# Layer 0's two normalisations on ScalarE (scale and bias per token) in place of VectorE

**Profiler page.** One profiled execution on the slowest core, in us unless ns is written; L12 is line 12 of the kernel. 1 busy time (PEld: TensorE's weight loads), 2 busy tenths in 40 slices (PEclk: granted clock), 3 DMA queues, 4 the chain that ended last, 5 costly groups with the idle time before them and its releaser, 6 DMA issues.

```text
span 445.0 us, 6566 instructions
## 1 busy us (share of the span) xinstructions
PE 401.5 (90%) x1971; PEld 184.4 (41%) x1971; DVE 330.9 (74%) x709; ACT 243.0 (55%) x432; POOL 89.8 (20%) x82
## 2 busy tenths in 40 slices
PE   8198998989985899999988999998999998989986
PEld 4045647474473523433522334542343542233334
DVE  4955897989746798676778877788887777888223
ACT  1014253431543116777665787666788657667742
POOL 2950313113035101043101125101024300000000
PEclk9789899999997999999998999999999999999999
DMA  8910000000056401036611026632024552000101
GB/s 244 380 66 2 0 25 0 24 1 1 1 177 178 145 24 50 2 119 192 193 46 28 1 74 184 195 100 74 1 71 135 179 162 73 1 1 1 49 0 47
DMA packets 25768, 36.08 MB, mean 81 GB/s; under 512 B 2120, under 2 KB 21000, under 8 KB 25744
## 3 DMA queue, kind: packets, MB, share of 16 engines
q1 hardware_dynamic: 25744, 35.79, 25.7%
HBM read 20.96 MB, written 14.69 MB: 80 GB/s over the span
## 4 chain that ended last, share of the span: by engine, by line
PE 62%; DVE 20%; issue 7%; ACT 6%; POOL 3%; DMA 1%; SPq 0%; DVEq 0%; ACTq 0%; POOLq 0%
PE ps L1381 12%; PE ps L1205 12%; PE ps L1365 9%; PE ps L1336 9%; DVE row_max L990 8%; PE ps L1191 4%; PE ps L1199 3%; DVE stats L802 2%; PE ps L1176 2%; PE ps L1251 2%; ACT probs L658 2%; POOL rstd L473 2%; PE ps L1395 1%; DVE xn_in L825 1%; DVE xn_mid L825 1%
## 5 line engine op out<-in xcount | busy, mean ns | idle before, releaser
L990 DVE TENSOR_REDUCE row_max<-ps 128x1 f32<-128x512 f32 x256 | 167.5, 686 | 45.0 <-PE ps L1336 44.2
L658 ACT ACTIVATE probs<-ps 128x512 f32<-128x512 f32 x256 | 142.3, 595 | 64.0 <-PE ps L1365 63.3
L1336 PE MATMUL ps<-k_stack,q_stack 99*128 99x512 bf16 x256 | 98.5, 385 | 7.5 <-DVE row_max L990 5.7
L1365 PE MATMUL ps<-q_stack,k_stack 101*128 101x512 bf16 x256 | 96.5, 383 | 5.0 <-ACT probs L658 5.0
L1381 PE MATMUL ps<-probs,v 128*32 128x512 f32 x512 | 70.9, 612 | 0.0
L1365 PEld LDWEIGHTS ps<-q_stack,k_stack 101*128 101x128 bf16 x256 | 24.5, 97 | 66.2 <-ACT probs L658 36.2
L1336 PEld LDWEIGHTS ps<-k_stack,q_stack 99*128 99x128 bf16 x256 | 25.0, 98 | 55.7 <-DVE row_max L990 38.3
L471 POOL TENSOR_TENSOR var_eps<-mean_var,eps_col 128x4 f32<-128x4 f32 x15 | 3.0, 199 | 193.3 <-DVE mean_var L809 193.3
L1205 PE MATMUL ps<-w_out,tanh_h 128*128 128x256 f32 x128 | 30.6, 380 | 0.2
L1114 PE MATMUL ps<-zeros 128*128 128x512 bf16 x87 | 27.7, 416 | 1.2 <-DVE zeros L749 1.2
L1205 PE MATMUL ps<-w_qv,xn_t 128*128 128x512 f32 x64 | 28.8, 592 | 0.0
(11 more groups left out here) (135 smaller groups left out, 519.0 us busy)
## 6 DMA issues: line engine op xcount, KB each, us to landing
scratch<-qk_part SPq DMA_DIRECT2D x16, 384.0 KB, 3.2
q_stack<-scratch SPq DMA_DIRECT2D x16, 384.0 KB
k_stack<-scratch SPq DMA_DIRECT2D x16, 384.0 KB
scratch<-qk_part SPq DMA_DIRECT2D x16, 256.0 KB, 2.5
scratch<-qk_part SPq DMA_DIRECT2D x16, 128.0 KB, 1.8
x<-in_x SPq DMA_DIRECT2D x1, 1536.0 KB, 13.6
out<-x SPq DMA_DIRECT2D x3, 512.0 KB, 3.2
mask_wide<-in_mask_BxSx_fk SPq DMA_DIRECT2D x4, 256.0 KB, 3.2
```

The source lines that it names most:

```text
L658: nc.scalar.activation(probs[:, s % PROBS, hh, :], ps[:, SCORES + u % 3, :], ACT.Exp).then_inc(probs_ready.sem, 1)
L990: nc.vector.tensor_reduce(row_max[:, g, n, m:m + 1], ps[:, MAXIMA + i % 2, :], AX.X, ALU.max).then_inc(a_read.sem, 1)
L1336: mm(ps[:, MAXIMA + i % 2, :], q_stack[0:K_MAX, h, n * P:(n + 1) * P], k_stack[0:K_MAX, h, :], start=True, stop=True).then_inc(a_ps.sem, 1)
L1365: mm(ps[:, SCORES + u % 3, :], k_stack[0:K_EXP, g * HG + hh, m * P:(m + 1) * P], q_stack[0:K_EXP, g * HG + hh, :], start=True, stop=True). ...
```

**Starting point.**

- median of three runs: 446.41 us
- span of the profiled execution: 445.0 us
- TensorE matmul busy: 401.5 us (90%)
- VectorE busy: 330.9 us (74%)
- ScalarE busy: 243.0 us (55%)
- GpSimd busy: 89.8 us (20%)
- chain that ended last, by engine: PE 62%, DVE 20%, issue 7%, ACT 6%, POOL 3%

**Reference program.**

```python
xn = _ln(x, ln_w, ln_b)                      # first normalisation
q = softmax((xn @ Wq + bq) per head, over features)
k = softmax((xn @ Wk + bk + mask) per head, over tokens)
v = (xn @ Wv + bv) * src_mask
y = q @ (k^T v)                              # per head
hh = _ln(y, ln2_w, ln2_b) * (1 + scale) + shift   # second normalisation
x = x + silu(hh) @ W_out + b_out
# _ln(x) = (x - mean) * (var + eps) ** -0.5 * w + b
```

**Patch.** For the normalisations 0 and 1 (layer 0), GpSimd also makes -mean and `shift0` = -mean * rstd, two more small operations, and signals after the second. ScalarE writes `xn` = Identity(x * rstd + shift0), one activation for each tile, and VectorE writes it no more. In ScalarE's stream the first normalisation stands between `b_take` and the copies of the transposed `xn`, the second behind `a_exp_k`; for the last batch it stands at step 3 of the first turn of layer 1, ahead of the copies that this step reads from TensorE. Waits are added where the small buffers are used again.

```diff
--- before.py
+++ after.py
@@ -116,6 +116,9 @@
         mean_var = [sb(f"mean_var{i}", [P, NT, 2]) for i in range(2)]
         var_eps = [sb(f"var_eps{i}", [P, NT]) for i in range(2)]
         rstd = [sb(f"rstd{i}", [P, NT]) for i in range(2)]
+        minus_mean = [sb(f"minus_mean{i}", [P, NT]) for i in range(2)]
+        minus_one = sb("minus_one", [P, NT])
+        shift0 = [sb(f"shift{i}", [P, NT]) for i in range(2)]
         spare = sb("spare", [P, 8])
         film_now = sb("film_now", [P, 2 * KT])
         mask_now = sb("mask_now", [P, NT])
@@ -245,9 +248,9 @@
         norm_y = counted("norm_y", G)
         dve_post = counted("dve_post", 2)
         mask_now_ready = counted("mask_now_ready", 1)
-        pool_norm = [counted(f"pool_norm{i}", 1) for i in range(4)]
-
-        SETUP_POOL = 6
+        pool_norm = [counted(f"pool_norm{i}", 2 if i < 2 else 1) for i in range(4)]
+
+        SETUP_POOL = 7
         STEPS = G * NT
 
         tail = {name: sem(f"tail_{name}") for name in ("sum", "stats", "var", "rstd", "xn", "tp", "half", "tanh", "silu", "out", "x")}
@@ -445,6 +448,7 @@
                 pool.wait_ge(s_setup_pool, k0[0])
 
             link(nc.gpsimd.memset(minus_half[:, :], -0.5))
+            link(nc.gpsimd.memset(minus_one[:, :], -1.0))
             link(nc.gpsimd.memset(eps_col[:, :], EPS))
 
             def clear():
@@ -468,9 +472,19 @@
 
                 m = i % 2
                 pool.wait_ge(stats_ready[i].sem, stats_ready[i].at(b, 1))
+                if i < 2 and not first(b):
+                    pool.wait_ge(xn_ready[i].sem, xn_ready[i].at(b - 1, NT))
+                if i >= 2 and first(b):
+                    pool.wait_ge(xn_ready[m].sem, xn_ready[m].at(B - 1, NT))
                 nc.gpsimd.tensor_tensor(var_eps[m][:, :], mean_var[m][:, :, 1], eps_col[:, :], ALU.add).then_inc(pool_norm[i].sem, 1)
                 pool.wait_ge(pool_norm[i].sem, pool_norm[i].at(b, 1))
-                nc.gpsimd.tensor_tensor(rstd[m][:, :], var_eps[m][:, :], minus_half[:, :], ALU.pow).then_inc(rstd_ready[i].sem, 1)
+                if i >= 2:
+                    nc.gpsimd.tensor_tensor(rstd[m][:, :], var_eps[m][:, :], minus_half[:, :], ALU.pow).then_inc(rstd_ready[i].sem, 1)
+                    return
+                nc.gpsimd.tensor_tensor(minus_mean[m][:, :], mean_var[m][:, :, 0], minus_one[:, :], ALU.mult)
+                nc.gpsimd.tensor_tensor(rstd[m][:, :], var_eps[m][:, :], minus_half[:, :], ALU.pow).then_inc(pool_norm[i].sem, 1)
+                pool.wait_ge(pool_norm[i].sem, pool_norm[i].at(b, 2))
+                nc.gpsimd.tensor_tensor(shift0[m][:, :], minus_mean[m][:, :], rstd[m][:, :], ALU.mult).then_inc(rstd_ready[i].sem, 1)
 
             def plus_bias(layer, b):
 
@@ -546,6 +560,13 @@
                 act.wait_ge(tp_ready[2 * layer].sem, tp_ready[2 * layer].at(b, f + 1))
                 nc.scalar.copy(xn_t[layer][:, f, :], ps[:, bank, :]).then_inc(xnt_ready[layer].sem, 1)
 
+            def norm_apply(i, b, src):
+
+                act.wait_ge(rstd_ready[i].sem, rstd_ready[i].at(b, 1))
+                for n in range(NT):
+                    nc.scalar.activation(xn[i][:, n, :], src[:, n, :], ACT.Identity, bias=shift0[i][:, n:n + 1],
+                                         scale=rstd[i][:, n:n + 1]).then_inc(xn_ready[i].sem, 1)
+
             def modulate(layer, b, f, bank):
 
                 act.wait_ge(tp_ready[2 * layer + 1].sem, tp_ready[2 * layer + 1].at(b, f + 1))
@@ -608,6 +629,7 @@
                 tanh(0, b)
 
             def stage_a(b):
+                norm_apply(0, b, tokens_of(b))
                 take_xn(b)
                 a_exp_k(b)
 
@@ -621,8 +643,10 @@
 
             def both(b, early=False):
                 b_take(b, 4, 2)
+                norm_apply(0, b + 1, tokens_of(b + 1))
                 take_xn(b + 1)
                 a_exp_k(b + 1)
+                norm_apply(1, b, y)
                 if early:
                     take_xn_t(1, 0, 0, EARLY_BANK)
                 modulated(b, (4, 6) if early else (4, 5))
@@ -643,6 +667,8 @@
             def last_b(s):
                 if s == TURN_AT:
                     b_take(B - 1, 0, 2)
+                if s == NORM_AT:
+                    norm_apply(1, B - 1, y)
                 if s == XN_AT:
                     modulated(B - 1, (0, 1))
 
@@ -804,6 +830,10 @@
             def mean_and_variance(i, b):
 
                 m = i % 2
+                if i < 2 and not first(b):
+                    dve.wait_ge(rstd_ready[i].sem, rstd_ready[i].at(b - 1, 1))
+                if i >= 2 and first(b):
+                    dve.wait_ge(rstd_ready[m].sem, rstd_ready[m].at(B - 1, 1))
                 nc.vector.tensor_copy(spare[:, i:i + 1], stats[m][:, 0, 0:1])
                 for n in range(NT):
                     last = nc.vector.bn_aggr(mean_var[m][:, n, :], stats[m][:, n, :])
@@ -928,7 +958,6 @@
                 st = StageA(b)
                 dve.wait_ge(loaded["x_first"], 16)
                 st.stats()
-                norm_apply(0, b, tokens_of(b))
                 biases0()
                 st.mask()
                 for f in range(KT):
@@ -946,7 +975,6 @@
                 new, old = StageA(b + 1), StageB(b, 4, 6)
                 new.stats()
                 old.attention()
-                norm_apply(0, b + 1, tokens_of(b + 1))
                 old.sums()
                 new.mask()
                 if early:
@@ -956,7 +984,6 @@
                 new.keys(1)
                 if early:
                     norm_apply(2, 0, tokens_of(0))
-                norm_apply(1, b, y)
                 new.take_qv(0)
                 new.take_qv(1)
                 new.centre(0)
@@ -975,8 +1002,6 @@
                 if s == Y_AT:
                     last_stage.sums()
                     last_stage.output()
-                if s == NORM_AT:
-                    norm_apply(1, B - 1, y)
                 if s == SILU_AT:
                     last_stage.silu()
                 if s == LAST_AT:
```

**Effect.** Faster: a run takes 1.3% less time than it did.

The changed kernel took 447.31 us (median of 22 runs, 438.61 to 453.51), against 446.50 us before (22 runs, 441.26 to 447.82). The changed kernel's runs fall into two groups, 9 at 438.6 to 442.0 us and 13 at 446.1 to 453.5 us, and the ratio to the kernel before, 0.9872 (0.9841 to 0.9903), is that of the better group; the profile shown here is of a run of the other (450.84 us, span 449.1 us), so the two groups are the thing to explain.

The account below looks back on a forecast made before the run. The prediction took TensorE to bound layer 0, with hand-overs through VectorE, ScalarE and GpSimd. Its terms, 1.2 + 0.2 - 1.5 - 0.8 - 1.3 = -2.2 us, gave 444.2 us, between 441.6 and 447.0 us.

Parts of the forecast that it names:

- the start: Weight scaling before the first keys: bias addition begins 0.8 us later, weights ready about one operation sooner, -1.3 us.
- the last batch: Last batch's second normalisation: 5.27 us on VectorE becomes about 1.85 us on ScalarE, the keys' copy waits, -0.8 us.
- case for a slower outcome: Start slips 0.7 us, second normalisation costs over 1.2 us in two stages, no relief at b = 2: about 449 us; slower 0.15.
- The stage b = 0: Up to batch 0's output projection: statistics ready early, 1.0 us gained in the first half, about +0.2 us left.
- The stage b = 1: Up to batch 1's output projection: second normalisation waits for the keys' second exponential, +1.2 us.
- the 0.2 us named for the first normalisation: Steady stage: ScalarE is free sooner but its tiles and GpSimd's operations take longer, so the end moves +0.2 us.
- The stage b = 2: Up to batch 2's output projection: VectorE, itself the chain, loses 1.37 us of work and reaches the keys sooner, -1.5 us.
- faster was forecast as likelier than slower: Whole kernel: chances of faster 0.45, within 0.5% 0.40, slower 0.15.

**Why the prediction was wrong.**

The forecast was 444.2 us, between 441.6 and 447.0 us, as a sum of -2.2 us in five terms: the start -1.3, the stages b = 0, 1 and 2 (the stretches that end with the output projection of batch 0, 1 and 2) +0.2, +1.2 and -1.5, the last batch -0.8. The median of 22 runs came at 447.3 us. Nine of them, the better runs, took 438.6 to 442.0 us, 0.9872 of the kernel before, some 441 us. Both figures lie outside the range.

**The main cause of the outcome is the order of two engines at the start, worth 12.4 us in the kernel before; beside it the normalisations on ScalarE cost about 4 us.** GpSimd adds the output bias to x and then clears three large buffers; VectorE scales four weight tiles, and TensorE's first keys wait for the last one. A scaling that is issued while one of these GpSimd operations runs does not end before it (up to 3.81 us in place of 0.48 us). In the profile before, all four scalings were caught, and the keys began at 21.75 us. The change makes the normalised tokens, which GpSimd's addition waits for, complete about 1 us later (10.61 us against 9.54 us), close to the time when VectorE may begin to scale the weights (10.2 to 12.6 us in the profiles); so from profile to profile none, one or more scalings get ahead. The two profiles of the changed kernel had none ahead (keys at 22.80 us) and one (21.21 us), and the kernel with the first normalisation alone on ScalarE had two (17.45 us).

Four kernels separate the two causes. With a wait that holds GpSimd's addition back until all four scalings are done, the kernel before took 435.01 us and the changed kernel 439.05 us (437.2 to 440.8, about the times of its better runs), and the keys began at 11.93 and 12.08 us. With no wait and none ahead in the profile, the kernel before took 447.43 us, and the change with batch 0's first normalisation back on VectorE took 452.19 us (449.3 to 453.6). So the change costs 4.0 us with all scalings ahead and 4.8 us with none, and the start moves either kernel by 12 to 13 us. How many scalings got ahead in a better run of the unedited change was not profiled. Their mean granted clocks (0.976 to 0.983) are those of the changed kernel with all scalings ahead (0.977 to 0.984) and above those with none (0.962 to 0.973), which fits but does not show it. The kernel before has such runs too: three of its 22 took 441.3 to 443.4 us, not profiled either.

**The first step that failed is the term for the start.** The prediction saw that a scaling ends with the GpSimd operation it overlaps and that the addition would start about 0.8 us later, and from this took one scaling ahead and a fixed -1.3 us. Where just that order came, in the second profile of the changed kernel, it brought 0.54 us, because three scalings were still caught. The term should have been a spread, from +1.05 us in the first profile to about -10 us for the keys with all four ahead. On top come 2.5 us behind the keys, because TensorE's work then follows at once: its granted clock was 1.00 from 14 to 27 us, where it was 0.61 in the kernel before. The prediction's case for a slower outcome priced a lost race at 0.7 us; the won race was priced at one operation only.

**The second step that failed is the price of the stages.** The forecast had them at -0.9 us with the last batch; with the start the same in both kernels the change is 4.0 us slower.

- The stage b = 0 was put at +0.2 us, since its statistics would be ready early. They are not: VectorE makes them behind its setup work (at 45.00 us before), and GpSimd's rstd ended at 48.26 us, just ahead of the tiles. So the first normalisation, which was to gain 1.0 us there, costs 0.92 us, the second 1.12 us, and the stage +2.04 us. The rows of the kernel before:

```profile
47.23 1.03 POOL L473 TENSOR_TENSOR rstd<-var_eps,minus_half 128x4 f32<-128x4 f32 x1
48.93 1.37 DVE L825 TENSOR_SCALAR xn_in<-x,mean_var,rstd 128x256 f32 x4
```

- The stage b = 1 was put at +1.2 us, or +1.4 us with the 0.2 us named for the first normalisation, and took +1.73 us at a granted clock of 1.00. The second normalisation's wait behind the exponentials was right: alone on ScalarE it cost 1.31 us, and 1.11 us beside the first. The first one cost 0.62 us and not 0.2 us: ScalarE is free sooner, as forecast, but waits 1.81 us for GpSimd's shift; the tiles begin only 0.1 us sooner than on VectorE, and they last 2.07 us against 1.37 us, where the estimate was 1.85 us. The row that the estimate came from has one per-token operand; this activation has two. The Trainium skill ("ScalarE: Activation LUTs", section "What ACT_TABLE_LOAD costs") states that each such pointer operand adds about 93 ns; the trace agrees, with 0.586 us for one tile here against 0.500 us for one with one operand.
- The stage b = 2 was put at -1.5 us and measured -1.52 us where the clock stayed at 1.00 (-1.54 us with the first normalisation alone on ScalarE): VectorE's relief of 1.37 us ahead of the keys is real. But in three of the four profiles with both normalisations on ScalarE the clock fell there, and +0.02 to +0.11 us is what was left.
- The last batch was put at -0.8 us and measured -0.99 us with all scalings ahead, -0.54, -0.15 and +0.18 us in the other profiles. VectorE's 5.27 us became 2.07 us on ScalarE, but ScalarE's copy of the last keys now ends behind them (144.45 us in the first profile), and TensorE comes to the transposes at a lowered clock either way.

**A cost that the prediction left out is the clock inside the stages.** In the first profile of the changed kernel TensorE waited 1.2 us for ScalarE's first tile and then did one transpose of 0.33 us every 0.49 us; behind that the granted clock was 0.50 from 78 to 80 us, and the attention output took 3.01 us in place of 1.95 us (the last row is that of the kernel before):

```profile
76.57 0.33 PE L1201 MATMUL ps<-consts,xn_in 128*128 128x128 f32 x1 [1.20 <-ACT xn_in L567]
77.06 0.33 PE L1201 MATMUL ps<-consts,xn_in 128*128 128x128 f32 x1 [0.17 <-ACT xn_in L567]
...
79.16 3.01 PE L1286 MATMUL ps<-att,q_t 128*128 128x128 f32 x16
```

```profile
75.42 1.95 PE L1261 MATMUL ps<-att,q_t 128*128 128x128 f32 x16
```

The stage b = 1 then took 27.75 us, against 26.19 us at 1.00. Stretches of the first profile, then of the changed kernel with all scalings ahead (length, busy time of PE, PEld, DVE, ACT and POOL, granted clock, DMA):

```profile
78.00:82.00 4.00, 3.96 (x21) 3.96 (x22) 0.17 (x1) 1.17 (x2) 2.50 (x2) 0.58 0.00 0
```

```profile
55.00:81.00 26.00, 22.96 (x104) 14.49 (x104) 18.07 (x46) 14.13 (x25) 5.65 (x10) 1.00 0.03 10
91.00:96.00 5.00, 4.84 (x24) 4.40 (x24) 2.82 (x12) 1.36 (x3) 3.68 (x4) 0.66 0.00 2
```

The first stretch lies in b = 1 of a run in which the clock fell; the second holds the same stage at the full clock. The third ate the gain of b = 2 in the run with all scalings ahead (+0.02 us there). In the kernel before, the clock stayed at 1.00 from 48 to 138 us. Over the four profiles with both normalisations on ScalarE, the stages differ from the kernel before as follows (us):

| stage | clock at 1.00 | with a fall of the clock |
|---|---|---|
| b = 0 | +1.88, +2.01, +2.04 | +3.26 |
| b = 1 | +1.71, +1.73 | +3.28, +3.34 |
| b = 2 | -1.52 | +0.02, +0.03, +0.11 |

So a fall costs 1.2 to 1.6 us, and each of these profiles has one or two of them. Without a fall the three stages would add up to about +2.2 us (an estimate from the first column: 2.0 + 1.7 - 1.5).

That faster was forecast as likelier than slower was right for the better runs alone, and there by luck: the start, forecast at -1.3 us, is worth up to 12.4 us, while the stages, forecast to gain 0.9 us, lose about 4 us.

**What to carry to other kernels.**

When a profile shows an operation ending with another engine's operation, look for what orders the two: if it is only the arrival of data, the time is a lottery that any edit upstream can turn, and one wait that settles the order may be worth more than the edit (12.4 us here, for one line in the kernel before). Move work to an idle engine only where its place in that engine's order is as early as the old one; a normalisation that must stand behind two exponentials cost 1.3 us in each of two stages though it relieved the busier engine. Compare two kernels with the race settled in both, or the race's outcome is taken for the effect of the change.

**What the runs showed of the hardware.**

- A VectorE scaling of 128x512 float32 in SBUF took 0.48 us by itself and 3.81 us beside a GpSimd memset of 3.54 us; of 128x256, 0.35 us and, beside a memset of 3.67 us, 3.68 us. In every such pair here the scaling lasted until just behind the end of GpSimd's operation (16.08 us against 15.79 us in this one), so it was held and not slowed by a share. The Trainium skill ("GPSIMD Engine Reference", section "1. Specifications") states that GpSimd's SBUF interfaces are shared with VectorE, with contention for some kinds of VectorE instructions; the trace agrees, and shows the size.
- An Identity activation of 128x256 float32 with scale and bias per token took 2.07 us for four in sequence, 1.5 times VectorE's 1.37 us for the same tiles; in the last batch ScalarE was not held by GpSimd's bias addition beside it (2.07 us), where VectorE was (5.27 us).
- TensorE's granted clock fell to 0.50 (78 to 80 us of the first profile; the lower of its two levels, 1.2 of 2.4 GHz) behind a stretch in which the engine waited 1.1 to 1.6 us and then did one transpose of 0.33 us every 0.49 us. In the four profiles of kernels with both normalisations on ScalarE this happened in six of twelve stages, and such a stage took 1.2 to 1.6 us longer; the same pattern left the clock at 1.00 in the other six, and what decides between the two was not tried.
